# A graph layer and a slice mixer on one core: held units contracted early, mixer weights through DRAM, slice tiles beside half units

## The chip, the cores and the metric

One core of a Trainium2 chip runs the program. The metric is the device time of one execution in microseconds (us). Engines are named as in the profile: PE multiplies matrices, DVE, ACT and POOL work on vectors, and SP only issues transfers (DMA). A wait on a semaphore holds up everything behind it on its engine.

## The reference, cut to what matters

```python
A_hat = adj + eye                                  # adj is 8192 x 8192, 268 MB
d = sum(A_hat, axis=1) ** -0.5
x = x + relu((d[:, None] * A_hat * d[None, :]) @ (layernorm(x) @ W.T))      # x is 8192 x 128
xn = layernorm(x)
fx, xm = xn @ W_fx.T, xn @ W_x.T                   # 8 heads of 64
sw = softmax((xm @ W_slice.T + b_slice) / temp)    # 8192 rows, 8 heads x 64 slices
st = (fx^T sw per head) / (sum of sw + 1e-5)       # 64 slice tokens of 512
ot = hydra(st)                                     # the mixer: in_w, conv, scan, fcD, norm, out_w
x = x + (sw @ ot per head) @ out_w.T + out_b
```

Output row I needs the degree of every column J that it is summed over, so a block of `adj` left of or on the diagonal can be used at its first reading, when the degrees of its columns are known. A block right of the diagonal must be kept or read again.

## The kernel before, in words

**Blocks and pieces.** `adj` is cut into 8 by 8 blocks of 1024 by 1024. A *row* K is a row of blocks, a *unit* is one half h (512 rows) of a block, and a *piece* is half a unit, 1.05 MB, one slot of a ring of five (`raw`). `plan_readings` lists all pieces in order, and the place of every contraction on PE. A slot is loaded anew once its piece has been taken by all its readers.

**First reading, rows 0 to 7, 32 pieces each.** Pieces of kind N only add to the degrees: ACT sums one half (L1025), DVE the other (L1227). In rows 0 to 3 a unit to be contracted is kind P: SP loads it (L681), PE turns it in eight *flips* (L768) that ACT and DVE copy out (L1041, L1190). In rows 4 to 7 it is kind C: POOL loads it in four transfers (L1658) in a layout that DVE turns by one stream transpose per piece (L1206); ACT and DVE sum it (L1029, L1231). Turned units lie in three buffers (`turned`), each of which is free when its unit has been contracted. The units of block (K, K+1) of rows 0 to 2 are *held*, in two places (the later one is `late`), until the degrees of row K+1 are known. A contraction is 8 steps (w), 16 matmul records (L792), into one of four accumulators `acc`.

**The end of a row.** After the last piece DVE sums the degrees, PE adds them up (`degrees`, L823 to L837), ACT takes the root (L1063), DVE scales the row's features (L1299, L1303). Then the two *diagonal* units of the row can be contracted. ACT copies finished sums out of `acc` (`save_sums`, L1071) at a piece count set by `saves`. `LEAD` says how many N pieces stand at a row's start.

**PE's order.** `TensorOrder` writes it out: flips of a new unit with the steps of a waiting one between them; a unit is contracted earlier only where its buffer is wanted.

**Mixer weights.** From row 5 on SP loads 17 weight pieces (L655), PE transposes them (L801), ACT copies them into `late` (L1054). At that row's start SP waits until ACT has taken all of row 4 (`W_ROW`, L693).

**SP's queue** is one list. In row 4, past ten pieces, it waits for the contraction of the last held unit and of the last flipped one before it stores nothing more and loads supports and x (L639, L628).

**Second reading.** 50 units of kind C, in two turned buffers; the third holds the slices' work. Beside it run the *tiles* of the slices, 128 rows each. Tile k on PE (`slice_step`): transpose into `bank_a` (L876), logits of tile k-1 (L884 to L886), the sums of tile k-5 (L891). Between them ACT copies the high part (L1110), DVE subtracts for the low part (L1431), adds the bias and takes the minimum, ACT exponentiates (L1117), DVE inverts the sum (L1450), POOL multiplies (L1701). The transpose of tile k waits until DVE has done the low part of tile k-1. `tile_steps` gives each unit one tile or two: 13 of the 47 units have two. DVE does a unit's tiles two units later, behind both stream transposes of that unit, and the first of these waits for PE to end the unit whose buffer it takes. Half rows that are finished pass `finish` (L867) on PE.

**The tail** after the last unit: four tiles, the mixer, and the output.

## Time and profile before

| | us |
|---|---|
| median of 3 runs | 1701.11 (1698.99 to 1702.73) |
| the profiled execution | 1700.89 |
| its span in the trace | 1699.2 |
| PE busy | 1341.2 |
| DVE busy | 1103.4 |
| end of the first reading (root of row 7's degrees) | 952.8 |
| last step of the second reading | about 1533 |

A busy PE counts its matmuls at their modelled lengths; a stretch in which PE ran at the lower granted clock counts longer. Idle time matters only where somebody waits for that engine. The first reading is best read row by row, from one root of the degrees (L1063) to the next: 111.1, 202.7, 309.0, 442.2, 563.6, 685.7, 815.3 and 952.8 us.

### The profile page before, as it was taken

To read this page: it belongs to the slowest core of one execution; us is meant where nothing else is said; L and a number is where in the kernel's file an instruction comes from. 1 tells how busy PE (TensorE), PEld (TensorE's weight loads), DVE (VectorE), ACT (ScalarE), POOL (GpSimd) and SP (SyncE) were. 2 spreads that over 40 slices of the span, in tenths; PEclk is the share of its full clock that TensorE was granted. 3 is DMA by queue.
4 is the path that set the end of the run, shared out by engine and by line. 5 is a ranking of instruction groups with operands and counts; after the bars stand their busy time and mean duration, and the time that the engine had idled before them with its cause. 6 is when DMAs were issued, how large, how long until landed. Compare 5 with 4: busy or idle time off the path is not lost. (4 is left out here: it accounts for less than half of the span.)

```text
span 1699.2 us, 15037 instructions
## 1 busy us (share of the span) xinstructions
PE 1341.2 (79%) x3962; PEld 693.2 (41%) x3962; DVE 1103.4 (65%) x1452; ACT 715.2 (42%) x2745; POOL 765.4 (45%) x1002
## 2 busy tenths in 40 slices
PE   1337889598966786996799587989988999995698
PEld 1234555355422333442344243444444444442454
DVE  5666765535569597787399467666656576665544
ACT  2555554434435455555356103444343444344211
POOL 1000000000435464676287445788787888753101
PEclk9957899799988898898799789989999999997679
DMA  7999997958999999899599746777777777748555
GB/s 295 407 367 394 358 350 305 339 188 306 286 262 272 317 289 311 260 291 289 149 287 291 217 143 197 223 229 232 227 234 220 229 225 235 215 130 173 112 119 154
DMA packets 226100, 430.13 MB, mean 253 GB/s; under 512 B 72392, under 2 KB 122696, under 8 KB 226016
## 3 DMA queue, kind: packets, MB, share of 16 engines
q0 software_dynamic: 119040, 219.01, 44.8%
q1 hardware_dynamic: 106976, 210.17, 36.0%
q8 instruction: 32, 0.52, 0.1%
q14 instruction: 52, 0.43, 0.1%
HBM read 405.20 MB, written 23.07 MB: 252 GB/s over the span
## 5 line engine op out<-in xcount | busy, mean ns | idle before, releaser
L792 PE MATMUL acc<-turned,store 128*128 128x512 f32 x1952 | 913.5, 616 | 38.7 <-DVE turned L1206 18.9
L1658 POOL DMA_DIRECT2D raw<-in_adj x816 | 580.6, 719 | 675.0 <-ACT x_in L1025 435.4
L1206 DVE STREAM_TRANSPOSE turned<-raw 128x2048 f32<-128x2048 f32 x204 | 464.6, 2297 | 215.7 <-PE acc L792 215.7
L792 PEld LDWEIGHTS acc<-turned,store 128*128 128x128 f32 x1952 | 376.9, 200 | 468.6 <-issue 440.6
L1227 DVE TENSOR_REDUCE part_n<-raw 128x1 f32<-128x1024 f32 x152 | 183.9, 1217 | 155.1 <-DMA raw<-in_adj 154.2
L1025 ACT ACTIVATE x_in<-raw 128x1024 f32<-128x1024 f32 x140 | 147.9, 1056 | 194.1 <-DMA raw<-in_adj 168.8
L1117 ACT ACTIVATE turned<-turned,neg_mx 128x64 f32<-128x64 f32 x512 | 170.4, 338 | 94.6 <-POOL turned L1701 94.6
L1029 ACT ACTIVATE store<-raw 128x256 f32<-128x256 f32 x336 | 135.3, 404 | 110.7 <-DMA raw<-in_adj 87.1
L768 PE MATMUL bank_ab<-ident,raw 128*128 128x128 f32 x556 | 101.2, 319 | 70.4 <-DMA raw<-in_adj 39.2
L768 PEld LDWEIGHTS bank_ab<-ident,raw 128*128 128x128 f32 x556 | 88.0, 199 | 127.7 <-issue 53.2
L1231 DVE TENSOR_REDUCE part_c<-raw 128x3 f32<-128x768 f32 x104 | 97.4, 937 | 32.3 <-DMA raw<-in_adj 31.8
L1117 ACT ACTIVATION_READ_ACCUMULATOR turned<-turned,neg_mx 128x1 f32 x512 | 98.0, 191 | 0.0
L1701 POOL TENSOR_TENSOR turned<-turned,rden 128x512 f32<-128x512 f32 x64 | 67.0, 1046 | 52.0 <-DVE rden L1450 40.7
L891 PE MATMUL bank_ab<-turned,store 128*128 128x512 f32 x128 | 79.6, 711 | 10.0 <-POOL turned L1701 10.0
L768 PE MATMUL bank_c<-ident,raw 128*128 128x128 f32 x276 | 49.5, 309 | 45.8 <-DMA raw<-in_adj 39.8
L1110 ACT ACTIVATE xnT<-bank_ab 128x128 fp32r<-128x128 f32 x64 | 17.7, 276 | 159.3 <-PE bank_c L886 151.8
L1707 POOL TENSOR_TENSOR turned<-turned 128x512 f32<-128x512 f32 x64 | 81.7, 1276 | 5.0
L768 PEld LDWEIGHTS bank_c<-ident,raw 128*128 128x128 f32 x276 | 43.2, 197 | 73.9 <-DMA raw<-in_adj 41.5
L876 PE MATMUL bank_ab<-ident,store 128*128 128x128 f32 x64 | 19.7, 307 | 62.2 <-DVE xnT L1431 62.2
L1128 ACT ACTIVATE nat<-bank_d,dcol 128x128 f32<-128x128 f32 x64 | 18.3, 368 | 119.0 <-PE bank_d L867 119.0
L1029 ACT ACTIVATION_READ_ACCUMULATOR store<-raw 128x1 f32 x336 | 62.8, 187 | 0.0
L1001 PE MATMUL acc<-turned,nat 128*128 128x512 f32 x128 | 60.1, 615 | 0.7 <-ACT nat L1173 0.7
(247 smaller groups left out, 1178.1 us busy)
## 6 DMA issues: line engine op xcount, KB each, us to landing
raw<-in_adj POOLq DMA_DIRECT2D x816, 256.0 KB, 6.1
raw<-in_adj SPq DMA_DIRECT2D x152, 1024.0 KB, 8.1
sw_dram<-turned SPq DMA_DIRECT2D x64, 256.0 KB, 4.0
raw<-sw_dram SPq DMA_DIRECT2D x64, 256.0 KB, 7.5
x_in<-in_x SPq DMA_DIRECT2D x16, 256.0 KB, 3.1
out_x<-turned POOLq DMA_DIRECT2D x16, 256.0 KB, 4.1
x_in<-in_L_ffn_hy_in_w SPq DMA_DIRECT2D x9, 256.0 KB, 6.7
store<-in_x SPq DMA_DIRECT2D x4, 512.0 KB, 7.9
```

The source lines that it names most:

```text
L768: ins = pe.transpose(flip_bank(g)[:, at:at + P], src, ident[:, :])
L792: ins = pe.matmul(acc[b][:, :], support(u.J, u.kind)[:, w, :], columns(u)[:, w, :], start=(u.first and w == 0), stop=(u.last and w == NW - ...
L891: pe.matmul(bank_b[:, :], xn[:, q % XN, :], sw[:, q % 2, :], start=(q == 0), stop=(q == TILES - 1), skip_group_check=True).then_inc(tt_don ...
L1025: act.activation(junk_of(p, None), raw[:, p.slot, 0:BK], ACT.Copy, accum_out=part_n[:, p.K % 2, T4 * p.h + 2 * p.r, p.J:p.J + 1]).then_inc ...
L1029: ins = act.activation(junk_of(p, u), raw[:, p.slot, u * WC:(u + 1) * WC], ACT.Copy, accum_out=part_c[:, p.K % 2, UP * (2 * p.h + p.r) + u ...
L1117: ins = act.activation(expd[:, q % 2, h * G:(h + 1) * G], logit[:, q % 2, h * G:(h + 1) * G], ACT.Exp, scale=-1.0, bias=neg_mx[:, q % 2, h ...
L1206: dve.transpose(columns(u)[:, :, p.r * PR:(p.r + 1) * PR].rearrange("p w (u q) -> p u w q", q=Q), raw[:, p.slot, :].rearrange("p (u w q) - ...
L1227: dve.tensor_reduce(part_n[:, p.K % 2, T4 * p.h + 2 * p.r + 1, p.J:p.J + 1], raw[:, p.slot, BK:2 * BK], AX.X, ALU.add).then_inc(piece_v, 1)
L1231: dve.tensor_reduce(part_c[:, p.K % 2, at + ACT_U:at + UP, p.J:p.J + 1], raw[:, p.slot, :].rearrange("p (u c) -> p u c", c=WC)[:, ACT_U:UP ...
L1658: pool.dma_start(raw[Q * a:Q * (a + 1), p.slot, :], src).then_inc(g_in[p.slot], 16)
L1701: pool.tensor_tensor(s3, expd[:, q % 2, :].rearrange("p (h g) -> p h g", h=H), rden[:, q % 2, :].unsqueeze(2).to_broadcast([P, H, G]), ALU ...
L1707: pool.tensor_tensor(sw_sum, sw_sum, sw[:, q % 2, :], ALU.add).then_inc(sw_done.sem, 1)
```

## The change

It moves work; almost nothing is computed otherwise.

1. *Held units at once.* In rows 0 to 3, after the degrees of a row, the held units and all but two of the diagonals (in row 0 both) are contracted before the next row's flips begin.
2. *Mixer weights.* They are loaded in rows 0 and 1, one behind every second piece from piece 9 on, transposed in `bank_d`, copied to a buffer, and stored to DRAM by SP eight pieces later in chunks of 512 bytes. After the contraction of row 7's diagonals one transfer of 3.98 MB brings them all back into `late`.
3. *Diagonals in their place.* `late` is thus free in rows 4 to 7 and takes their diagonal units. The three turned buffers are left to the others.
4. *Row starts.* Rows 4 to 7 begin with two N pieces and not six; the wait at the start of row 5 is gone; SP's long wait of row 4 comes four pieces later; `saves` in rows 5 to 7 at ten pieces and not six.
5. *Half units and two banks.* Tiles are spread over half units, on every engine. The transposes go to `bank_a` and `acc[3]` in turn, the second reading sums into three accumulators, and the transpose of tile k waits for the low part of tile k-2.

```diff
+LEAD_C = 2
+WEIGHTS = 17
+W_FROM = 9
...
-        for item in sums[:LEAD] + spread(keep + below, sums[LEAD:]) + [("C", h, K) for h in range(2)]:
+        lead = LEAD if K < FLIPPED else LEAD_C
+        for item in sums[:lead] + spread(keep + below, sums[lead:]) + [("C", h, K) for h in range(2)]:
+            if K <= 1:
+
+                while weights < WEIGHTS and W_FROM + 2 * weights < ring.n:
+                    order.items.append(("weight", weights, K - 1))
...
+            elif J == K >= FLIPPED:
+                take(u, ("held", 1, h))
...
-        order.degrees(K)
-        if K < blocks - 2:
+        order.degrees(K, weights)
+        if K < FLIPPED:
+
             order.waiting += held_before + diagonal
+            for _ in range(len(order.waiting) - 2 if held_before else 2):
+                order.contract()
         else:
 
-            carried = held_before + diagonal
...
-            u = Unit(I, h, J, J == start, J == blocks - 1, (f + 2) % 4, "C")
+            u = Unit(I, h, J, J == start, J == blocks - 1, (f - 2) % 3, "C")
             i = len(second)
             second.append((f, *ring.unit(u)))
-            take(u, ("turned", min(third) if i == 0 else (i + seq) % 2))
...
-    tile_steps = [[] for _ in range(U2)]
+
+    tile_steps = [[] for _ in range(2 * U2)]
     for k in range(IN_STEP):
-        tile_steps[STEP0 + k * (U2 - STEP0) // IN_STEP].append(k)
+        tile_steps[2 * STEP0 + k * 2 * (U2 - STEP0) // IN_STEP].append(k)
...
+        w_raw = [support(J, kind).rearrange("p (a t) d -> p a (t d)", a=2)[:, i] for J, kind in ((2, "P"), (0, "C"))
+                 for i in range(2)]
+        w_out = [support(J, kind).rearrange("p (a t) d -> p a (t d)", a=2)[:, i] for J, kind in ((3, "P"), (1, "C"))
+                 for i in range(2)]
...
+        xT = (bank_a, acc[3])
...
-        W_ROW = 5
-        hosts = [u.m for row in first_plan[W_ROW:] for u in row_units(row) if u.J < u.K][T4:]
-
-        turn_after = {hosts[i]: i for i in range(len(units))}
-        copy_after = {hosts[i + 2]: i for i in range(len(units))}
-        load_after = {hosts[i]: i for i in range(2, len(units))}
...
-            return K if K >= FLIPPED and done == 16 else K + 1 if K + 1 < FLIPPED and done == 8 else None
+            return K if K >= FLIPPED and done == 16 else K + 1 if K + 1 < FLIPPED and done == 20 else None
...
-                at.setdefault(18 if K - 2 in HELD else 6, []).append(K - 1)
+                at.setdefault(18 if K - 2 in HELD else 10, []).append(K - 1)
...
+            def store_w(u):
+                k, dst = units[u][2], units[u][3]
+                sp.wait_ge(c_copied, u + 2)
+                sp.dma_start(dst, w_out[u % 4].rearrange("p (t k) -> p t k", t=T4)[:, :, 0:k]).then_inc(w_stored[u % 4], 16)
...
-                if K == W_ROW:
-
-                    sp.wait_ge(piece_a, row[0][1][0].n)
-                    load_w(0)
-                    load_w(1)
...
+                        if p.n in weight_with:
+                            load_w(weight_with[p.n])
+                        if p.n - 8 in weight_with:
+                            store_w(weight_with[p.n - 8])
...
-                    if reached(10) and K == FLIPPED:
+                    if reached(14) and K == FLIPPED:
...
+            sp.wait_ge(mm_done, m_first)
+            sp.dma_start(late[:, 0:W_SIZE], late_dram[:, 0:W_SIZE]).then_inc(w_back, 16)
...
-                            pe.wait_ge(fin_sums, f - 3)
+                            pe.wait_ge(fin_sums, f - 2 if f > 4 else 1)
...
+            def weight(w, K):
+                k = units[w][2]
+                pe.wait_ge(w_landed[w % 4], 16 * (w // 4 + 1))
+                if w >= 1:
+                    pe.wait_ge(c_copied, w + 1)
+                if K >= 0:
+                    wait_step(pe, deg_a, "sqrt", K)
...
+                    ins = pe.transpose(bank_d[:, t * P:t * P + k], w_raw[w % 4][0:k, t * P:(t + 1) * P], ident[0:k, 0:k])
...
-                    if k >= 1:
-                        pe.wait_ge(xtl_done, k)
-                    pe.transpose(bank_a[:, 0:P], xn[:, k % XN, :], ident[:, :]).then_inc(xt_done, 1)
+                    if k >= 2:
+                        pe.wait_ge(xtl_done, k - 1)
+                    elif k == 1:
+
+                        pe.wait_ge(fin_sums, 2)
+                    pe.transpose(xT[k % 2][:, 0:P], xn[:, k % XN, :], ident[:, :]).then_inc(xt_done, 1)
...
+                    hi, lo = xnT_hi[q % 2], xnT_lo[q % 2]
...
+                    if v is u and w == NW // 2 - 1:
+                        for k in tile_steps[2 * i]:
+                            slice_step(k)
...
+            def copy_weight(w):
+                copy_flips_before(weight_at[w])
+                if w >= 4:
+                    act.wait_ge(w_stored[w % 4], 16 * (w // 4))
+                k = units[w][2]
+                copy_c(w + 1, w_out[w % 4].rearrange("p (t k) -> p t k", t=T4)[:, :, 0:k],
+                       bank_d[:, :].rearrange("p (t k) -> p t k", t=T4)[:, :, 0:k])
...
+                    if p.r == 0 and i >= 2:
+                        for k in tile_steps[2 * i - 4]:
+                            slice_logits(k)
+                            slice_rows(k)
...
-                if i + 2 < U2:
-                    for p in second_plan[i + 2][2]:
-                        load(p)
-                if i >= 2:
-                    for k in tile_steps[i - 2]:
-                        slice_step(k)
-            for k in tile_steps[U2 - 2]:
-                slice_step(k)
-            for k in tile_steps[U2 - 1][:-1]:
+                for r in range(2):
+                    if i + 2 < U2:
+                        load(second_plan[i + 2][2][r])
+                    if i >= 2:
```

**PE at the start of row 3.** The last row of degrees (L823, L837; after: L866, L880), then the flips (bank_ab and bank_c from raw) and the contractions (acc; "late" is the held unit's buffer). Before:

```order
L823 MATMUL bank_d<-low,row_st 128x8
L837 MATMUL bank_d<-nsum,ident 128x8
L768 MATMUL bank_ab<-ident,raw 128x128 x8
L792 MATMUL acc<-late,store 128x512
L768 MATMUL bank_c<-ident,raw 128x128 x4
L792 MATMUL acc<-late,store 128x512
L768 MATMUL bank_ab<-ident,raw 128x128 x4
L792 MATMUL acc<-late,store 128x512
L768 MATMUL bank_ab<-ident,raw 128x128 x4
```

After:

```order
L866 MATMUL bank_d<-low,row_st 128x8
L880 MATMUL bank_d<-nsum,ident 128x8
L829 MATMUL acc<-late,store 128x512 x16
L805 MATMUL bank_ab<-ident,raw 128x128 x8
L829 MATMUL acc<-turned,store 128x512
L805 MATMUL bank_c<-ident,raw 128x128 x4
L829 MATMUL acc<-turned,store 128x512
L805 MATMUL bank_ab<-ident,raw 128x128 x4
L829 MATMUL acc<-turned,store 128x512
```

Both held units (16 matmuls from `late`) now stand ahead of the first flip; the flips then go with the next unit.

**SP from row 4 to row 6.** `raw<-in_adj` are pieces, `store<-sup_dram` and `store<-in_x` supports and x, `x_in<-in_L_ffn_hy_in_w` weights. Before:

```order
L665 DMA raw<-in_adj 128x2x1024 x29
L633 DMA sup_dram<-store 128x1024
L639 DMA store<-sup_dram 32x8x128 x8
L628 DMA store<-in_x 32x8x128 x4
L665 DMA raw<-in_adj 128x2x1024 x5
L655 DMA x_in<-in_L_ffn_hy_in_w 128x512 x2
L665 DMA raw<-in_adj 128x2x1024 x6
L628 DMA store<-in_x 32x8x128 x4
L665 DMA raw<-in_adj 128x2x1024
```

After:

```order
L696 DMA raw<-in_adj 128x2x1024 x18
L659 DMA sup_dram<-store 128x1024
L665 DMA store<-sup_dram 32x8x128 x8
L654 DMA store<-in_x 32x8x128 x4
L696 DMA raw<-in_adj 128x2x1024 x11
L654 DMA store<-in_x 32x8x128 x4
L696 DMA raw<-in_adj 128x2x1024 x6
```

The weights are gone from between the pieces. The wait before the second batch of supports stands behind more pieces of row 4.

**PE in the second reading, a unit that has two tiles.** L876 (after: L915) is the transpose of a tile, L884 to L886 (L922 to L924) the logits of the tile before, L891 (L929) the sums of an older one. Before, the end of the unit and both its tiles:

```order
L891 MATMUL bank_ab<-turned,store 128x512
L876 MATMUL bank_ab<-ident,store 128x128
L884 MATMUL bank_c<-W_log_hi,xnT 128x512
L885 MATMUL bank_c<-W_log_hi,xnT 128x512
L886 MATMUL bank_c<-W_log_lo,xnT 128x512
L891 MATMUL bank_ab<-turned,store 128x512
L792 MATMUL acc<-turned,store 128x512 x8
```

After, from the end of the first tile, which stands after the unit's fourth step:

```order
L929 MATMUL bank_ab<-turned,store 128x512
L829 MATMUL acc<-turned,store 128x512 x4
L915 MATMUL acc<-ident,store 128x128
L922 MATMUL bank_c<-W_log_hi,xnT 128x512
L923 MATMUL bank_c<-W_log_hi,xnT 128x512
L924 MATMUL bank_c<-W_log_lo,xnT 128x512
L929 MATMUL bank_ab<-turned,store 128x512
L829 MATMUL acc<-turned,store 128x512 x8
```

Four steps of the contraction now stand between two tiles; the second transpose writes `acc`.

## Rows read from the trace of the kernel before

**Rows 1.** The page's first line.
```profile
span 1699.2 us, 15037 instructions
```

**Rows 2.** Windows: stretch, length, busy PE, PEld, DVE, ACT, POOL, PEclk, DMA share, GB/s.
```profile
0.00:202.70 202.70, 98.11 (x426) 71.43 (x426) 130.01 (x224) 99.11 (x179) 6.46 (x22) 0.82 0.94 362
202.70:309.00 106.30, 93.97 (x389) 56.58 (x388) 66.83 (x100) 53.83 (x101) 0.00 (x0) 0.92 0.85 326
309.00:442.20 133.20, 106.54 (x420) 62.02 (x420) 62.78 (x74) 53.97 (x100) 2.91 (x4) 0.90 0.75 275
442.20:563.60 121.40, 87.28 (x195) 39.39 (x196) 85.53 (x95) 57.69 (x231) 53.84 (x76) 0.85 0.95 282
563.60:685.70 122.10, 94.60 (x223) 42.98 (x222) 93.54 (x100) 62.92 (x266) 72.78 (x103) 0.88 1.01 308
685.70:815.30 129.60, 107.55 (x287) 51.12 (x288) 100.53 (x102) 71.99 (x322) 88.82 (x126) 0.90 1.00 277
815.30:952.80 137.50, 117.46 (x271) 52.72 (x270) 107.61 (x106) 64.51 (x306) 90.80 (x128) 0.91 0.87 246
952.80:1533.00 580.20, 512.54 (x1309) 248.37 (x1310) 369.41 (x529) 208.93 (x1093) 414.95 (x508) 0.92 0.69 209
```

**Rows 3.** The same view, two stretches that differ in the size of a transfer's pieces.
```profile
50.00:100.00 50.00, 16.25 (x71) 13.16 (x72) 30.34 (x33) 25.82 (x47) 0.00 (x0) 0.79 1.02 404
1533.00:1560.00 27.00, 12.44 (x37) 6.73 (x35) 14.44 (x31) 11.39 (x60) 5.96 (x6) 0.76 1.11 203
```

**Rows 4.** Timeline of ACT: start, length, instruction, idle before it; row 3, row 7.
```profile
313.69 1.06 ACT L1025 ACTIVATE x_in<-raw 128x1024 f32<-128x1024 f32 x1 [1.41 <-DMA raw<-in_adj]
316.25 1.06 ACT L1025 ACTIVATE x_in<-raw 128x1024 f32<-128x1024 f32 x1 [1.41 <-DMA raw<-in_adj]
...
922.17 0.42 ACT L1029 ACTIVATE store<-raw 128x256 f32<-128x256 f32 x1 [1.51 <-DMA raw<-in_adj]
925.78 0.42 ACT L1029 ACTIVATE store<-raw 128x256 f32<-128x256 f32 x1 [1.51 <-DMA raw<-in_adj]
```

**Rows 5.** Timeline of PE, starts of rows 2 and 3.
```profile
216.40 1.12 PE L768 MATMUL bank_c<-ident,raw 128*128 128x128 f32 x4 [3.01 <-DMA raw<-in_adj]
...
321.39 1.97 PE L768 MATMUL bank_ab<-ident,raw 128*128 128x128 f32 x8 [12.47 <-DMA raw<-in_adj]
```

**Rows 6.** Timelines of SP's queue and of ACT, row 4.
```profile
473.43 1.86 SPq L628 DMA_DIRECT2D store<-in_x  x4
...
486.62 1.06 ACT L1025 ACTIVATE x_in<-raw 128x1024 f32<-128x1024 f32 x1 [20.66 <-DMA raw<-in_adj]
```

**Rows 7.** Waits of SP's queue (total, times, longest); timeline of DVE, row 7.
```profile
SPq L655 <- PE bank_c L801: 162.8, 14, 46.1
SPq L655 <- ACT junk L1029: 34.6, 1, 34.6
...
824.44 2.31 DVE L1206 STREAM_TRANSPOSE turned<-raw 128x2048 f32<-128x2048 f32 x1 [11.93 <-PE acc L792]
845.72 2.31 DVE L1206 STREAM_TRANSPOSE turned<-raw 128x2048 f32<-128x2048 f32 x1 [13.59 <-PE acc L792]
```

**Rows 8.** Waits of PE; timelines of PE and DVE in the second reading.
```profile
PE bank_ab L876 <- DVE xnT L1431: 62.2, 16, 7.2
...
1217.08 7.03 PE L792 MATMUL acc<-turned,store 128*128 128x512 f32 x16
1223.98 0.48 PE L884 MATMUL bank_c<-W_log_hi,xnT 128*128 128x512 f32 x1
1229.68 0.45 PE L876 MATMUL bank_ab<-ident,store 128*128 128x128 f32 x1 [3.89 <-DVE xnT L1431]
1230.18 0.79 PE L884 MATMUL bank_c<-W_log_hi,xnT 128*128 128x512 f32 x1
...
1224.22 4.51 DVE L1206 STREAM_TRANSPOSE turned<-raw 128x2048 f32<-128x2048 f32 x2 [1.19 <-PE acc L792]
1229.25 0.28 DVE L1431 TENSOR_TENSOR xnT<-bank_ab,xnT 128x128 fp32r<-128x128 f32 x1
```

More of the change, by code:

```diff
@@ L137, in flip, with degrees @@
             self.matmul(now, w)
-    def degrees(self, K):
-        self.items.append(("degrees", K, len(self.items)))
+    def degrees(self, K, weights):
+        self.items.append(("degrees", K, weights))
 def plan_readings(blocks, ring):
@@ L150, in plan_readings @@
     held_before = []
+    weights = 0
     def take(u, buf):
@@ L189, in plan_readings @@
         first.append(row)
-        order.degrees(K)
-        if K < blocks - 2:
+        order.degrees(K, weights)
+        if K < FLIPPED:
             order.waiting += held_before + diagonal
+            for _ in range(len(order.waiting) - 2 if held_before else 2):
+                order.contract()
         else:
-            carried = held_before + diagonal
+            carried = diagonal
         held_before = held
-    third = {b for b in range(TURNED)} - {u.buf[1] for u in diagonal}
     for f in range(2, 2 * blocks):
@@ L383, in gnn_slice_ffn @@
         x_landed = [sem(f"x_landed{i}") for i in range(2)]
-        w_landed = [sem(f"w_landed{i}") for i in range(2)]
+        w_landed = [sem(f"w_landed{i}") for i in range(4)]
+        w_stored = [sem(f"w_stored{i}") for i in range(4)]
+        w_back = sem("w_back")
         c_filled = sem("c_filled")
@@ L594, in gnn_slice_ffn @@
         first_units = {u for row in first_plan for u in row_units(row)}
+        weight_with = {W_FROM + 2 * w: w for w in range(WEIGHTS)}
+        weight_at = {o[1]: i for i, o in enumerate(pe_order) if o[0] == "weight"}
         degrees_at = {o[1]: i for i, o in enumerate(pe_order) if o[0] == "degrees"}
@@ L730, in _ @@
             load_x(1)
+            sp.wait_ge(mm_done, m_first)
+            sp.dma_start(late[:, 0:W_SIZE], late_dram[:, 0:W_SIZE]).then_inc(w_back, 16)
             work = [(last_unit[f - 2] + 3, 0, f) for f in range(2, FB)]
[L733 removed]
+            work += [(j // 2 + 5, 1, k) for j in range(2 * U2) for k in tile_steps[j]]
             for _, kind, k in sorted(work):
@@ L815, in _, with degrees @@
             wait_step(pe, set_v, "blog_sum")
-            def degrees(K):
+            def degrees(K, weights):
                 if K >= 1:
                     wait_step(pe, deg_a, "sqrt", K - 1)
+                if weights:
+                    pe.wait_ge(c_copied, 1 + weights)
                 if K < FLIPPED:
@@ L854, in _ @@
                     flip(u, i)
+                elif kind == "weight":
+                    weight(u, i)
                 else:
                     matmul(u, i)
-                    if i == NW - 1:
-                        turn_weights_after(u)
             def finish(f):
@@ L1086, in _ @@
                         copy_flips(p.n)
+                        if p.n - 3 in weight_with:
+                            copy_weight(weight_with[p.n - 3])
                         done += 1
-                    if u and u.m in copy_after:
-                        w = copy_after[u.m]
-                        if w == 0:
-                            act.wait_ge(mm_done, max(v.m for v in all_units if v.buf[0:2] == ("held", 1)) + 1)
-                        k, dst = units[w][2], units[w][3]
-                        copy_c(w + 1, dst, bank_c[:, :].rearrange("p (t k) -> p t k", t=T4)[:, :, 0:k])
             degree_root(NB - 1)
@@ L1395, in finish_sums @@
                     had = natural(rows[:, f, :]) if K < FLIPPED else streamed(rows[:, f, :])
-                    for to, new, before in zip(natural(row_st[:, :]), streamed(acc[(f + 2) % 4][:, :]), had):
+                    for to, new, before in zip(natural(row_st[:, :]), streamed(acc[(f - 2) % 3][:, :]), had):
                         ins = dve.tensor_tensor(to, new, before, ALU.add)
```

138 lines of the change are left out of this document (68 added, 70 removed).

## The prediction

> **What bounds the kernel now.** I read the windows first, cut at the roots of the row degrees, then the timelines of the engines that wait, and the waits last. The terms below are worked out against the profiled execution: 1700.9 us, of which 1699.2 are its span [rows 1]; the median of the runs shown is 1701.1, so nothing has to be shifted.
>
> The windows fall into four parts [rows 2]. Rows 0 and 1 have the DMA engines at 0.94 and PE at 98 of 203 us: transfers bound them. Rows 2 and 3 show PE at 94 of 106 and 107 of 133 us with DMA at only 0.85 and 0.75: PE's order bounds them. Rows 4 to 7 are at 0.95, 1.01, 1.00 and 0.87 of the DMA engines, and nobody is full the whole time. The second reading, 580 us, has PE at 513 us and DMA at 0.69: PE bounds it, and at a mean granted clock of 0.92.
>
> What a piece costs in transfer is the distance of two ACT starts that both waited for one: 316.25 - 313.69 = 2.56 us for a natural piece, 925.78 - 922.17 = 3.61 us for a piece of kind C [rows 4]. With 32 pieces a row (4: 12 natural and 20 C; 5: 8 and 24; 6: 4 and 28; 7: 32 C) transfer alone needs 82 us for a natural row and 103, 107, 111 and 116 us for rows 4 to 7. They took 121.4, 122.1, 129.6 and 137.5 us, rows 2 and 3 took 106.3 and 133.2 [rows 2]. These differences are what the change can reach in the first reading.
>
> **Part by part.**
>
> **Weights in rows 0 and 1: +24 us.** 3.98 MB are loaded there, and 3.98 MB stored, which is new. A stretch of large pieces has share 1.02 at 404 GB/s, so 2.5 us per MB; a stretch that reads many 512-byte pieces has 1.11 at 203 GB/s, so 5.5 us per MB [rows 3]. Loads: 10 us. Stores: 10 to 22 us; I take 18, near the second, as their chunks are of that size. Of the 28 us some lie in time that the DMA engines have free: 0.06 of 203 us is 12 us [rows 2], mostly ahead of the first piece, so I take off 4. Range: +8 to +32. PE's 68 transposes and ACT's 17 copies are covered by idle time (PE 98 and ACT 99 of 203 us). New waits: SP waits for ACT's copy before each store, with the next pieces behind it; the copy comes three pieces after its weight and the store eight, so five pieces, 13 us, lie between. PE waits for each weight with the flips behind it; The degrees' matmuls of rows 0 and 1 wait for the copies.
>
> The Trainium skill (DMA: Bandwidth & Descriptors, Specifications) puts the smallest transfer at full rate at 512 B. By that the stores would cost 10 us and the sum would be 8 us lower. The second stretch above, in which L681 reads the slices' weights back in such pieces, speaks against it, so the row decides.
>
> **Held units at once: -15.5 us.** At the start of row 3 PE has nothing to do for 12.47 us until the first flip's piece lands; at the start of row 2 for 3.01 us [rows 5]. Now a unit (7.03 us, [rows 8]) in row 2 and two in row 3 fill these gaps and are gone from between the later flips. PE is what the ring's slots wait for there, and the transfer floor of 82 us is far, so the gain is not hidden. Bounds: 0, if the flips' latency holds the ring anyway, and 15.5.
>
> **SP's queue in row 4: -10 us.** SP ends its wait for the last flipped unit at 473.43, then issues x and the next piece; that piece reaches ACT at 486.62 after an idle 20.66 us [rows 6]. Moved four pieces back, the wait ends before the piece behind it could be used. But with two N pieces ahead and not six, the first C unit that needs a diagonal's buffer comes three natural pieces earlier: 3 x 2.56 = 7.7 us of DMA work less is at hand while PE works through the held units and diagonals. 20.7 - 7.7 = 13; I take 10. Bounds: 0 and 20.7.
>
> **Rows 5 to 7: -41.5 us.** They lie 389.2 - 334 = 55 us above their transfer floors. Part of this is weights: SP stood 162.8 us behind PE's transposes and once 34.6 us for ACT at the start of row 5 [rows 7], with natural pieces queued behind; the bytes themselves are 10 us. Part is buffers: at the start of row 7 DVE waits 11.93 and 13.59 us for a contraction that frees one [rows 7], as two of three hold diagonals. Both go. What is late next is PE: 16 units x 6.9 = 110 us between the roots of rows 6 and 7, and it runs some 20 us at the lower clock there; so not all 55 but three quarters. Bounds: -18 (only row 7's idle share, 0.13 x 137.5, as rows 5 and 6 have none) and -55.
>
> **Second reading: -20 us.** In a unit with two tiles PE waits for DVE's low part: 62.2 us in 16 waits, 3.9 each, 13 of them in such units [rows 8]. DVE first does both stream transposes, 4.51 us, from the end of the contraction (1224.22), then the low part (1229.25). Cut in halves, one transpose, 2.25 us, stands ahead of it. But then the matmul of the logits waits, not the transpose: 0.3 + 2.25 + 0.28 + some 0.15 from the unit's end gives 2.7 us after the transpose. 13 x 1.2 = 16 us. The other 13 neighbouring halves reach over a unit's end: both transposes and the low part, 4.5 + 0.3 us, beside 1.7 us of tile and 3.4 of contraction: they just fit. After such a wait PE runs at the lower of its two levels, 1.2 and not 2.4 GHz: the same matmul takes 0.79 and not 0.48 us [rows 8]; a granted 0.92 over 580 us is 93 us at that level. I give 4 us for less of it. Bounds: -60 (all waits) and the third rival. The reload of 3.98 MB (10 us at the rate above) lies in a window with 0.31 x 580 = 180 us of free DMA time; three accumulators are enough, as half rows end two units before their bank is wanted: both 0. Without this cover they cost 10 us.
>
> The tail: 0. Sum: 24 - 15.5 - 10 - 41.5 - 20 = -63, so 1638 us.
>
> **The rivals.**
>
> *The second reading gives nothing* (20 in 100): the neighbouring halves that just fit begin to wait, and take back what the shorter waits give. For it: their margin is 0.3 us. Against: DVE has 211 us idle there. 1658 us.
>
> *Rows 4 to 7 are bound by transfers now* (14 in 100): the shares of 0.95 to 1.01 mean what they say, and pieces freed earlier only queue. Row 4 gives nothing and rows 5 to 7 give 18: 1638 + 10 + 23.5 = 1672 us. Against: pieces of kind C landed 3.61 us apart in row 7 while its share was 0.87. The Trainium skill (DMA: Bandwidth & Descriptors, Issuing engines are not separate DMA queues) has all issuers' transfers interleave on the same 16 engines; the trace agrees, with 1.01 where SP and POOL both load.
>
> *Slower* (7 in 100): every pair of neighbouring halves waits as two tiles in one unit do now. There are 26 such pairs in the place of 13 units. The price of one is 3.9 us and, by the lower clock, 93 / 2 / 13 = 3.6 us more. 26 x 7.5 is 98 us over today's; with the -43 of the first reading, 1755 us. It decides from 19 such waits on (6 x 7.5 = 45). Against: two transposes now stand between halves of one unit, not four.
>
> *The front queue* (4 in 100): SP's waits for copies in rows 0 and 1 chain with loads, stores and flips, 2.6 us more for each of 17 stores and 17 loads: +88, 1726 us.
>
> **How the numbers follow.** The forecast has 50 in 100. 5 are left for better than 1585 (row 4 at 20.7, rows 5 to 7 at 55, the second reading at 60: 1574). The range 1585 to 1690 takes in the first two rivals and both at once (1692, nearly). The forecast's own range is 1610 to 1665. A measurement of this kernel can tell 0.2%, 3.4 us, from no change. Faster: 87 in 100. Within it: 3. Slower: 10, of which 7 and a part of the front queue.
>
> **What would show it.** Right: the root of row 1's degrees some 24 us later, row 3 some 12 shorter, no ACT wait of 20 us in row 4, rows 5 to 7 at 112 to 120 us each with starts of C pieces near 3.6 us apart, and in the second reading 13 waits of PE near 2.7 us at the logits in place of those at the transposes. Wrong: rows 0 and 1 longer by over 35 us, DVE still waiting over 10 us at row starts, or waits at the logits in more than 19 places.

## The result, and the profile after

The changed kernel takes 1660.49 us (median of 4 runs, 1657.67 to 1663.77), the kernel before 1700.05 us beside it: a ratio of 0.977 (95% interval 0.974 to 0.980), 40 us faster. The forecast was 1638 us. Sign and range were right, the size was not: 40 us of the expected 63 came.

Windows of the changed kernel, cut at the roots of the row degrees, at the last contraction and at the end; columns and stretches as in [rows 2]:

```profile
0.00:229.20 229.20, 116.05 (x494) 85.83 (x494) 130.19 (x224) 106.41 (x197) 6.44 (x22) 0.73 0.94 355
229.20:338.90 109.70, 93.68 (x388) 56.78 (x388) 66.69 (x100) 53.72 (x100) 0.00 (x0) 0.92 0.83 316
338.90:454.50 115.60, 103.39 (x421) 59.91 (x420) 62.80 (x74) 53.89 (x99) 4.30 (x6) 0.97 0.86 318
454.50:580.30 125.80, 82.61 (x192) 37.36 (x192) 85.40 (x95) 57.87 (x230) 59.80 (x86) 0.85 0.96 285
580.30:693.10 112.80, 88.30 (x207) 39.94 (x208) 93.30 (x99) 60.92 (x260) 70.69 (x101) 0.89 1.03 302
693.10:806.70 113.60, 101.77 (x239) 46.58 (x240) 102.39 (x104) 66.50 (x309) 83.25 (x119) 0.94 1.04 289
806.70:929.70 123.00, 114.49 (x271) 51.87 (x270) 104.71 (x105) 64.37 (x305) 90.27 (x128) 0.96 0.98 276
929.70:1497.60 567.90, 505.19 (x1315) 242.32 (x1315) 366.93 (x529) 208.20 (x1093) 414.42 (x508) 0.95 0.74 224
1497.60:1658.30 160.70, 121.83 (x441) 67.53 (x441) 86.79 (x125) 42.20 (x155) 34.78 (x36) 0.79 0.57 135
```

Against [rows 2], stage by stage, with what the prediction gave each (the second reading ends here with its last contraction, at 1533.4 us before and 1497.6 after):

| stage | before | after | measured | forecast |
|---|---|---|---|---|
| rows 0 and 1 | 202.7 | 229.2 | +26.5 | +24 |
| row 2 | 106.3 | 109.7 | +3.4 | -3 |
| row 3 | 133.2 | 115.6 | -17.6 | -12.5 |
| row 4 | 121.4 | 125.8 | +4.4 | -10 |
| rows 5 to 7 | 389.2 | 349.4 | -39.8 | -41.5 |
| second reading | 580.6 | 567.9 | -12.7 | -20 |
| tail | 165.8 | 160.7 | -5.1 | 0 |

Row 4 and row 2 account for 21 of the 22 us that are missing; the misses of the other stages nearly cancel.

Row 4, timelines of SP's queue, DVE, ACT and PE in the changed kernel (start, length, instruction, idle before it), and DVE's line of before that belongs to ACT's in [rows 6]:

```profile
480.54 8.35 SPq L665 DMA_DIRECT2D store<-sup_dram  x8
489.37 5.86 SPq L654 DMA_DIRECT2D store<-in_x  x4
...
477.23 2.31 DVE L1248 STREAM_TRANSPOSE turned<-raw 128x2048 f32<-128x2048 f32 x1 [10.72 <-PE acc L829]
512.22 1.22 DVE L1269 TENSOR_REDUCE part_n<-raw 128x1 f32<-128x1024 f32 x1 [10.56 <-DMA raw<-in_adj]
...
512.22 1.06 ACT L1065 ACTIVATE x_in<-raw 128x1024 f32<-128x1024 f32 x1 [11.62 <-DMA raw<-in_adj]
...
487.11 27.73 PE L829 MATMUL acc<-turned,store 128*128 128x512 f32 x64 [3.05 <-ACT store L1119]
```

```profile
486.62 1.22 DVE L1227 TENSOR_REDUCE part_n<-raw 128x1 f32<-128x1024 f32 x1 [14.68 <-DMA raw<-in_adj]
```

ACT has no wait of 20 us any more, as forecast, but the wait is not gone. At the same place of SP's queue, behind supports and x, ACT now waits 11.62 us and DVE 10.56, where they waited 20.66 [rows 6] and 14.68. A second wait has come up. At 477.23 DVE has waited 10.72 us for PE to contract a diagonal of row 3 whose buffer the second C unit wants. At 512.22 it has waited 10.56 us for a natural piece whose issue stood behind the supports (8.35 us) and x (5.86 us) in SP's queue. PE's waits in row 4, before, then after:

```profile
PE bank_d L829 <- DVE nat L1289: 16.9, 1, 16.9
PE acc L792 <- ACT store L1071: 14.9, 1, 14.9
```

```profile
PE bank_d L872 <- DVE nat L1331: 25.2, 1, 25.2
PE acc L829 <- DVE turned L1248: 13.1, 2, 12.5
PE acc L829 <- ACT store L1119: 3.1, 1, 3.1
```

PE's wait for ACT's save fell from 14.9 to 3.1 us, but PE got nothing from it: it waits 12.5 us for a turned unit instead, and 25.2 in the place of 16.9 for the row's last sums. The row also moves more. 285 GB/s over 125.8 us are 35.85 MB, 282 over 121.4 were 34.23 [rows 2], while row 5 moves 34.1 MB in the place of 37.6. So a part of row 5's loading now lies in row 4, and the two rows together fell by 4.9 us, from 243.5 to 238.6.

PE's waits in the window of the second reading (total, times, longest), then PE and DVE around one of them:

```profile
PE bank_c L922 <- DVE turned L1480: 41.9, 25, 3.2
...
1198.96 0.27 PE L915 MATMUL bank_ab<-ident,store 128*128 128x128 f32 x1
1202.38 0.79 PE L922 MATMUL bank_c<-W_log_hi,xnT 128*128 128x512 f32 x1 [3.14 <-DVE turned L1480]
...
1199.23 2.31 DVE L1248 STREAM_TRANSPOSE turned<-raw 128x2048 f32<-128x2048 f32 x1 [0.89 <-PE acc L829]
1201.47 0.25 DVE L1473 TENSOR_TENSOR xnT<-acc,xnT 128x128 fp32r<-128x128 f32 x1
1201.65 0.67 DVE L1480 TENSOR_TENSOR turned<-bank_c,b_log 128x512 f32<-128x512 f32 x1
```

The waits at the transposes [rows 8] are gone. PE now waits at the logits, for DVE's bias add of the tile before (L1480), which reads the one bank that the logits go to. The reader can follow the 3.14 us: the unit ends, only then may DVE's transpose begin (1199.23), and the tile work of the unit's middle stands behind it.

### The profile page after: what moved, and what is told of

It is laid out like the page before. It is cut to its first block and busy times, and to the rows that moved or that the text cites. A ratio compares the mean times of both kernels' runs of the same rounds, so it can differ in the third digit from the quotient of the medians.

```text
span 1658.3 us, 15068 instructions
## 1 busy us (share of the span) xinstructions
PE 1327.3 (80%) x3962; PEld 688.1 (41%) x3962; DVE 1099.2 (66%) x1452; ACT 714.1 (43%) x2745; POOL 763.9 (46%) x1002
## 5 line engine op out<-in xcount | busy, mean ns | idle before, releaser
L829 PE MATMUL acc<-turned,store 128*128 128x512 f32 x1824 | 846.1, 611 | 25.1 <-DVE turned L1248 15.4
L1248 DVE STREAM_TRANSPOSE turned<-raw 128x2048 f32<-128x2048 f32 x188 | 429.7, 2294 | 203.0 <-PE acc L829 203.0
L829 PEld LDWEIGHTS acc<-turned,store 128*128 128x128 f32 x1824 | 348.9, 197 | 422.1 <-issue 411.0
L1065 ACT ACTIVATE x_in<-raw 128x1024 f32<-128x1024 f32 x152 | 160.5, 1056 | 193.1 <-DMA raw<-in_adj 167.1
L1069 ACT ACTIVATE x_in<-raw 128x256 f32<-128x256 f32 x416 | 167.6, 404 | 157.9 <-DMA raw<-in_adj 119.9
L929 PE MATMUL bank_ab<-turned,store 128*128 128x512 f32 x128 | 76.9, 688 | 3.8 <-POOL turned L1748 3.5
L1069 ACT ACTIVATION_READ_ACCUMULATOR x_in<-raw 128x1 f32 x416 | 77.6, 187 | 0.0
L1737 POOL TENSOR_TENSOR rstd<-mvx,half 128x4 f32<-128x4 f32 x16 | 16.5, 1030 | 123.9 <-DVE mvx L1462 123.9
L829 PE MATMUL acc<-late,store 128*128 128x512 f32 x160 | 71.3, 604 | 1.9 <-DVE store L1345 1.9
L922 PE MATMUL bank_c<-W_log_hi,xnT 128*128 128x512 f32 x64 | 32.6, 509 | 49.9 <-DVE turned L1480 47.4
L805 PE MATMUL bank_c<-ident,raw 128*128 128x128 f32 x276 | 52.0, 320 | 15.5 <-ACT store L1081 8.3
## 6 DMA issues: line engine op xcount, KB each, us to landing
late_dram<-store SPq DMA_DIRECT2D x15, 256.0 KB, 10.7
```

The source lines that it names most:

```text
L805: ins = pe.transpose(flip_bank(g)[:, at:at + P], src, ident[:, :])
L829: ins = pe.matmul(acc[b][:, :], support(u.J, u.kind)[:, w, :], columns(u)[:, w, :], start=(u.first and w == 0), stop=(u.last and w == NW - ...
L929: pe.matmul(bank_b[:, :], xn[:, q % XN, :], sw[:, q % 2, :], start=(q == 0), stop=(q == TILES - 1), skip_group_check=True).then_inc(tt_don ...
L1065: act.activation(junk_of(p, None), raw[:, p.slot, 0:BK], ACT.Copy, accum_out=part_n[:, p.K % 2, T4 * p.h + 2 * p.r, p.J:p.J + 1]).then_inc ...
L1069: ins = act.activation(junk_of(p, u), raw[:, p.slot, u * WC:(u + 1) * WC], ACT.Copy, accum_out=part_c[:, p.K % 2, UP * (2 * p.h + p.r) + u ...
L1248: dve.transpose(columns(u)[:, :, p.r * PR:(p.r + 1) * PR].rearrange("p w (u q) -> p u w q", q=Q), raw[:, p.slot, :].rearrange("p (u w q) - ...
```

## The experiments

Each edit is made on the changed kernel. Every kernel was also cut into stages by the same roots; us, from one profiled execution each:

| kernel | rows 0, 1 | 2 | 3 | 4 | 5 to 7 | second reading | tail |
|---|---|---|---|---|---|---|---|
| changed kernel | 229.2 | 109.8 | 115.6 | 125.8 | 349.4 | 567.8 | 160.8 |
| e1, DVE's order | 227.8 | 108.8 | 114.7 | 124.1 | 351.6 | **568.1** | 158.8 |
| e9b, POOL's order | 225.7 | 107.1 | 115.1 | 124.7 | 350.0 | **569.1** | 158.4 |
| e9, both orders | 225.8 | 110.1 | 113.9 | 125.3 | 349.8 | **525.6** | 158.3 |
| e7, whole units | 225.0 | 109.6 | 120.2 | 128.6 | 350.3 | **581.2** | **165.2** |
| e2, one early unit | 230.1 | **106.4** | 114.7 | 125.6 | 349.2 | 571.0 | 161.0 |
| e6, x later | 225.2 | 108.1 | 113.3 | **120.7** | 350.4 | 571.0 | 159.2 |
| e3, lead of six | 226.5 | 107.7 | 120.1 | **122.1** | **358.5** | 570.5 | 159.1 |
| e8, diagonals in turned buffers | 227.1 | 109.6 | 115.0 | 127.2 | **399.6** | 576.5 | 160.2 |
| e11, both older | 230.1 | 106.5 | 114.9 | 127.1 | **383.9** | 576.0 | 159.1 |
| e5a, stored twice | **237.9** | 107.2 | 114.0 | 126.9 | 348.4 | 570.4 | 159.1 |
| e5b, second store in 2 KB runs | **238.9** | 108.7 | 117.9 | 124.9 | 351.4 | 570.8 | 159.2 |
| e10, e9 with e2 and e6 | 229.5 | **107.3** | 116.4 | **122.6** | 348.9 | **528.3** | 160.2 |

A stage whose code an edit does not touch shows what an execution varies by: 225 to 230 us in rows 0 and 1, 106.5 to 110.1 in row 2, 113 to 120 in row 3, 124 to 129 in row 4, 348 to 352 in rows 5 to 7, 568 to 571 in the second reading (576 in e8 and e11, in which row 7's diagonals lie in the turned buffers when it begins; why that costs 5 us was not taken apart). Only what lies outside these is read as an effect.

**e1: DVE's tile work ahead of its transposes**

```diff
                 for p in pieces:
+                    if p.r == 0 and i >= 2:
+                        for k in tile_steps[2 * i - 4]:
+                            slice_logits(k)
+                            slice_rows(k)
                     dve.wait_ge(g_in[p.slot], p.landed)
                     turn(p)
-                    if p.r == 0 and i >= 2:
-                        for k in tile_steps[2 * i - 4]:
+                    if p.r == 0 and i >= 3:
+                        for k in tile_steps[2 * i - 3]:
                             slice_logits(k)
                             slice_rows(k)
...
-                if i >= 2:
-                    for k in tile_steps[2 * i - 3]:
-                        slice_logits(k)
-                        slice_rows(k)
```

> Of the changed kernel, VectorE alone is ordered anew in the second reading: the tile work of a unit's first half (low part, bias, minimum) stands ahead of the first stream transpose of the unit two later, that of its second half between that unit's two transposes. Theory A, the waits at the logits (47.4 us in 29 places, 1.6 each) are VectorE's order: a middle tile's work stands behind a transpose that cannot begin before the end of that very unit, while VectorE idles 4 to 5 us. Then the waits of 3.14 us go, of 47 us under 12 are left, the second reading falls from 567.9 to 528 to 540 us and the whole to 1620 to 1633 us. Theory B, the tile chain is bound by GpSimd and ScalarE (ScalarE's exponentials waited 187 us for GpSimd): VectorE then only waits earlier, for the high part of ScalarE, the transposes behind it start later, and the second reading stays within 5 us of 567.9, the whole 1655 to 1664 us.

Ratio to before 0.978 (0.975 to 0.981), as the changed kernel's; the second reading stayed at 568.1 us. Its waits of PE, then POOL and PE around one of the new ones:

```profile
PE bank_ab L929 <- POOL turned L1748: 28.1, 10, 4.4
PE bank_c L922 <- DVE turned L1480: 12.9, 8, 2.1
...
1201.58 1.03 POOL L1737 TENSOR_TENSOR rstd<-mvx,half 128x4 f32<-128x4 f32 x1 [9.08 <-DVE mvx L1462]
1205.48 1.05 POOL L1748 TENSOR_TENSOR turned<-turned,rden 128x512 f32<-128x512 f32 x1
...
1206.59 2.07 PE L929 MATMUL bank_ab<-turned,store 128*128 128x512 f32 x2 [3.28 <-POOL turned L1748]
```

Theory A was right that the order makes the waits: 41.9 us fell to 12.9. It was wrong on their worth, and theory B had the time: 28.1 us of waits for POOL came in their place, of which the changed kernel shows none there. The rows show how: POOL stood 9.08 us for DVE's statistics of a half row (L1737), with its transfers and the next tile's weights queued behind, and PE waited for those weights. DVE also waits earlier, as theory B said: 103.8 us for ACT's high part in this window, 10.0 in the changed kernel. That POOL is too busy, which B took for the bound, is what e9 tests.

**e9 and e9b: POOL's root behind the unit's transfers and tile work**, with e1's edit (e9) and without it (e9b)

```diff
             for i in range(U2):
-                for f in range(FB):
-                    if last_unit[f] + 3 == i:
-                        roots(f)
...
                         for k in tile_steps[2 * i - 4 + r]:
                             slice_step(k)
+                for f in range(FB):
+                    if last_unit[f] + 3 == i:
+                        roots(f)
```

> The kernel with VectorE's tile work moved ahead, in which PE's waits for VectorE at the logits had fallen to 12.9 us, waits of 28.1 us for GpSimd's weights had come up and the second reading had stayed at 568.1 us; here GpSimd's reciprocal root of a half row (L1737, which waited 15 times for VectorE's statistics, 109.7 us in all) is moved behind that unit's transfers and tile work. Theory A, GpSimd's queue behind that wait is what took over: PE's waits for the weights fall under 8 us, its waits for tile work under 20 us in all, and the second reading to 530 to 548 us, the whole to 1615 to 1636 us. Theory B, GpSimd is too full to catch up (5.7 us of issues and 3.1 us of tile work per unit of some 12): the waits only move, and the second reading stays at 560 to 570 us.

> Of the changed kernel, GpSimd's root of a half row is moved behind that unit's transfers and tile work, and VectorE's order is left as it is. Theory A, both had to go: PE's waits at the logits for VectorE stay at 35 to 42 us and the second reading at 555 to 568 us, while VectorE's order alone gave nothing and both together 42 us. Theory B, GpSimd's wait alone held it: the second reading falls to 525 to 545 us.

e9: ratio 0.953 (0.950 to 0.957), second reading 525.6 us, 42 less and 4 below the band that theory A gave. e9b: ratio 0.976 (0.972 to 0.980), second reading 569.1 us, 1 above theory A's band. Windows of the second reading with PE's waits, e9 first, then e9b:

```profile
925.00:1450.50 525.50, 492.30 (x1315) 239.04 (x1315) 367.19 (x529) 209.18 (x1093) 414.87 (x508) 0.96 0.80 242
PE bank_c L922 <- DVE turned L1480: 12.8, 8, 2.1
```

```profile
922.70:1491.70 569.00, 507.18 (x1315) 244.15 (x1315) 367.58 (x529) 209.14 (x1093) 413.64 (x508) 0.95 0.74 223
PE bank_c L922 <- DVE turned L1480: 41.0, 25, 3.2
```

Theory A held in kind both times, and POOL was not too busy. Each order alone gives nothing, both together 42 us: two queues hold the same chain of tiles, and whichever is left sets it. PE's idle time went from 62.7 to 33.2 us and its busy time from 505.2 to 492.3, at a granted clock of 0.96.

**e7: tiles behind whole units, with the two banks kept**

```diff
-        tile_steps[2 * STEP0 + k * 2 * (U2 - STEP0) // IN_STEP].append(k)
+        tile_steps[2 * (STEP0 + k * (U2 - STEP0) // IN_STEP) + 1].append(k)
```

> Of the changed kernel, the tiles stand behind whole units of the second reading again, as before the change (13 units with two tiles), but keep the two banks and two buffers of the change. Theory A, the halves gave the second reading its 13 us: the logits of the second tile in a unit wait for its low part, which stands behind both stream transposes (4.5 us), 13 waits of some 4 us in the place of 25 of 1.6; the second reading is 576 to 584 us (567.8 of the changed kernel, 580.7 before), the whole 1668 us on a chip where the changed kernel takes 1658. Theory B, the second bank gave it, as the next transpose no longer waits: the second reading stays within 4 us of 568.

Ratio 0.986 (0.983 to 0.989). Window and PE's waits of its second reading:

```profile
933.50:1514.70 581.20, 510.78 (x1312) 248.63 (x1312) 369.06 (x529) 208.15 (x1093) 414.10 (x508) 0.92 0.72 217
PE bank_c L922 <- DVE turned L1480: 52.0, 12, 6.5
```

Theory A: the second reading is back at 581 us (580.6 before), and the tail at 165.2 (165.8 before). The second bank by itself moved the waits and removed none: in this window 54.6 us stood at the transposes before, 52.0 stand at the logits here. The half units gave the 13 us here and the 5 us of the tail.

**e2: one early unit in row 2**

```diff
-            for _ in range(len(order.waiting) - 2 if held_before else 2):
+            for _ in range(len(order.waiting) - (3 if K == 1 else 2) if held_before else 2):
```

> Of the changed kernel, one unit and not two is contracted at the start of row 2; all else is as it is. Theory A, the second early unit is missing later: the unit K2 h0 J0 is flipped with no contraction between its groups, so PE waits for ScalarE's and VectorE's copies (7.0 + 3.3 + 2.0 us of such waits in row 2 against 4.2 + 2.0 before). Then row 2 falls from 109.8 to 105 to 107 us, the waits for copies of 12.3 us halve, and the whole to 1657 us. Theory B, row 2 is longer because x of row 3 and the supports' store now stand in the middle of the row (from the 14th piece on): row 2 stays within 1 us of 109.8, the 6-us gap between the landings of its pieces 13 and 14 too, and the whole at 1660 us.

Ratio 0.981 (0.978 to 0.985). PE's waits in row 2, of the changed kernel, then of e2:

```profile
PE bank_ab L805 <- ACT turned L1081: 7.0, 5, 3.0
PE bank_c L805 <- ACT store L1081: 3.3, 1, 3.3
```

```profile
PE bank_ab L805 <- ACT turned L1081: 4.3, 5, 2.1
PE bank_c L805 <- DMA raw<-in_adj: 2.7, 1, 2.7
```

The changed kernel contracts two units before the first flip, and then flips K2 h0 J0 with nothing beside it. With one kept back, all waits of row 2 for ACT's copies fall from 12.6 to 8.4 us (10.5 to 12.9 in the ten other kernels with two early units, 8.0 in e10), and the wait of [rows 5] for the first piece returns, 2.7 us. The mechanism is there, but worth less than expected: they did not halve, and the row's 106.4 us lie a tenth below what it varies by, so its length does not prove the gain. The whole is no shorter than the changed kernel's 0.977.

**e6: x of row 4 loaded at the 22nd piece and not the 14th**

```diff
-            return K if K >= FLIPPED and done == 16 else K + 1 if K + 1 < FLIPPED and done == 20 else None
+            return K if K >= FLIPPED and done == (26 if K == FLIPPED else 16) else K + 1 if K + 1 < FLIPPED and done == 20 else None
...
-                    if reached(14) and K >= FLIPPED:
+                    if reached(22 if K == FLIPPED else 14) and K >= FLIPPED:
```

> Of the changed kernel, the loading of row 4's x is moved from its 14th piece to its 22nd, and VectorE's and ScalarE's work on it from the 16th to the 26th piece. SyncE issues it in 5.9 us after the 8.4 us of two supports' loads, and the natural pieces 14 and 15 of row 4 stand behind both. Theory A, SyncE's queue sets row 4's middle: these two pieces land 6 us earlier, VectorE's idle 10.6 us there falls to 4 to 5, and row 4 falls from 125.8 to 119 to 121 us, the whole to 1655 us. Theory B, row 4 is bound by its bytes: they come later instead, row 4 stays within 2 us of 125.8. Theory C, the norm at the 26th piece delays the row's end: row 4 rises by 3 to 6 us.

Ratio 0.977 (0.973 to 0.981); row 4 took 120.7 us, outside what it varies by. SP's queue and DVE in row 4, and its window:

```profile
508.01 2.08 SPq L654 DMA_DIRECT2D store<-in_x  x4
498.96 1.22 DVE L1269 TENSOR_REDUCE part_n<-raw 128x1 f32<-128x1024 f32 x1 [5.08 <-DMA raw<-in_adj]
446.70:567.40 120.70, 83.12 (x191) 37.45 (x192) 85.49 (x95) 57.85 (x230) 59.77 (x85) 0.88 0.99 294
```

Theory A: the wait of 10.56 us became 5.08, the row 5 us shorter. With a share of 0.99 its transfers now fill the row. The total does not resolve 5 us of 1660.

**e3: a lead of six natural pieces; e8: diagonals in the turned buffers; e11: both**

```diff
-LEAD_C = 2
+LEAD_C = 6
...
-            elif J == K >= FLIPPED:
-                take(u, ("held", 1, h))
```

> Of the changed kernel, six natural pieces and not two lead rows 4 to 7, as before the change. Theory A, the short lead costs row 4: its second C unit waits 10.7 us on VectorE for a diagonal of row 3 to be contracted. Then row 4 falls from 125.8 to 116 to 120 us and rows 5 and 6 rise by up to 3 us each, the whole 1652 to 1658 us. Theory B, row 4 is bound by its transfers (share 0.96): what is not waited for at its start is waited for behind the supports' loads, row 4 stays within 2 us of 125.8, and the whole within 3 us of 1660. Theory C, the short lead is what gave rows 5 to 7 their 40 us: rows 5 to 7 rise by over 15 us together and the whole is over 1670 us.

> Of the changed kernel, the diagonals of rows 4 to 7 lie in the three turned buffers again, as before the change, all else as it is. Theory A, the buffers are half of the 40 us that rows 5 to 7 gained: VectorE waits at the starts of rows 5, 6 and 7 for contractions that free a buffer (11.9 and 13.6 us at row 7 before the change); rows 5, 6 and 7 rise by 4 to 10 us each, the whole by 15 to 28 us. Theory B, the weights' absence from these rows gave it all: rows 5 to 7 rise by under 3 us each, the whole by under 6 us.

> Of the changed kernel, rows 4 to 7 have both their older lead of six natural pieces and their diagonals in turned buffers; what is left of the change in rows 5 to 7 is that no weights are loaded and turned there. Theory A, the weights' absence is a part of the gain: rows 5 to 7 take 355 to 375 us together (389.2 before, 349.4 changed). Theory B, the buffers with the short lead are all of it: 382 to 395 us. Rows 4 and 3 as with the lead of six alone (122 and 120 us).

Ratios: e3 0.985 (0.982 to 0.988), e8 1.011 (1.009 to 1.013), e11 1.003 (1.001 to 1.005). Rows 5 to 7 make a square:

| | diagonals held | diagonals turned |
|---|---|---|
| lead of two | 349.4 | 399.6 |
| lead of six | 358.5 | 383.9 |

The wait of DVE for a buffer in rows 5 to 7, in the changed kernel, e8 and e11:

```profile
DVE turned L1248 <- PE acc L829: 19.3, 8, 10.6
```

```profile
DVE turned L1246 <- PE acc L827: 70.7, 9, 16.4
```

```profile
DVE turned L1246 <- PE acc L827: 63.0, 9, 15.4
```

e11 against 389.2 us before: without weights in these rows, but with the older lead and buffers, rows 5 to 7 gain 5 us. Row 4 loses as much, so rows 4 to 7 take 511.0 us in e11 and 510.6 before. So theory B, near the edge of its band: of the 40 us the place for the diagonals gives 25, the short lead behind it 9, and all else 5. Neither is a gain by itself to be added: at a lead of two the place is worth 50, and without the place the short lead loses 16. For e8 theory A was right in kind and half in size: 50 us and not 15 to 28. e3 matched none of its three: row 4 fell by 3.7 us, row 5 alone rose by 10 (112.8 to 122.7). The trace shows where row 5's 10 us went, ACT first, then POOL:

```profile
607.66 0.60 ACT L1119 ACTIVATE store<-acc 128x512 f32<-128x512 f32 x1 [10.58 <-PE acc L829]
614.52 0.60 ACT L1119 ACTIVATE store<-acc 128x512 f32<-128x512 f32 x1 [6.27 <-PE acc L829]
...
617.75 16.94 POOL L1705 DMA_DIRECT2D raw<-in_adj  x24 [16.48 <-ACT nat L1069]
```

The save stands at ten pieces. With six of them natural, ACT reaches it 10.58 us before PE has ended those sums (no such wait at this save in the changed kernel), and POOL waits 16.48 us for the slots that ACT has not yet read. So the lead's 9 us belong to lead and `saves` together, and e11, which has both at these values, shows the same wait of 10.7 us; no run on the changed kernel has the older lead with the older `saves`. In e11 row 4 took 127.1 and not 122 us, so the lead shortens row 4 only where the diagonals are held.

**e5a and e5b: each weight stored twice**, the second time in runs of 512 bytes (e5a, to a tensor laid out as `late_dram`) or 2048 (e5b, to `again_dram[:, u, :, 0:k]`, in which a weight's four parts are adjacent)

```diff
                 sp.dma_start(dst, w_out[u % 4].rearrange("p (t k) -> p t k", t=T4)[:, :, 0:k]).then_inc(w_stored[u % 4], 16)
+                sp.dma_start(units_again[u], w_out[u % 4].rearrange("p (t k) -> p t k", t=T4)[:, :, 0:k])\
+                    .then_inc(w_stored[u % 4], 16)
```

> Of the changed kernel, each weight is stored twice to DRAM in rows 0 and 1, the second time to a tensor of its own in the same runs of 512 bytes: 3.98 MB more. Theory A, 512-byte runs cost about the 5.5 us per MB read for the stretch with such pieces: rows 0 and 1, 229.2 us together, rise by 16 to 24 us. Theory B, stores of such runs cost what large ones cost (2.5 us per MB): they rise by 7 to 12 us.

> The same doubled stores, the second of each in runs of 2048 bytes (of four adjacent 512-byte parts). Theory A: rows 0 and 1 rise by 7 to 12 us, half of what the 512-byte runs cost. Theory B: as much as with 512-byte runs, within 3 us.

Ratios 0.983 (0.981 to 0.986) and 0.984 (0.980 to 0.987). Windows of rows 0 and 1, e5a, then e5b:

```profile
0.00:237.80 237.80, 117.70 (x494) 87.76 (x494) 130.20 (x224) 106.33 (x196) 6.44 (x22) 0.73 0.96 359
```

```profile
0.00:238.90 238.90, 116.57 (x494) 86.25 (x494) 130.36 (x224) 106.42 (x197) 6.44 (x22) 0.86 0.95 357
```

Eleven kernels without the doubling took 227.5 us on average. 3.98 MB more cost 10.4 us in short runs and 11.4 in long ones, 2.6 and 2.9 us per MB: theory B. The trace shows the two lengths: 19640 packets under 2 KB in e5a's window, 12984 in e5b's, 11688 in the changed kernel's. As these rows vary by 5 us, the difference of 1 us says nothing.

**e10: e9 with e2's and e6's edits**

> That kernel with one early unit at row 2 (3.4 us less in row 2 when alone) and the later loading of row 4's x (5.1 us less in row 4 when alone). If the pieces add up, rows 2 and 4 take 106.4 and 120.7 us and the whole is 8.5 us below the kernel with GpSimd's root moved: 1607 to 1628 us if the second reading fell to 530 to 548, 1645 to 1650 us if it did not. If they don't, row 3 or 5 takes back what rows 2 and 4 gave (rows 3 and 5 of 117 to 120 us in the place of 115.6 and 112.8).

Ratio 0.950 (0.948 to 0.951), 1612 us: the fastest kernel here, 3% below the changed one. Rows 2 and 4 took 107.3 and 122.6 us, in the direction expected but less than alone; whether it beats e9 (0.953) these intervals do not settle.

## Why the prediction was right or wrong, step by step

- **Weights, +24: right in sum by luck, wrong in two of its terms.** The stores were put at 18 us, because a stretch that reads 512-byte pieces moved half as many bytes per us as one with large pieces [rows 3]. e5a shows 10.4. The Trainium skill (DMA: Bandwidth & Descriptors, Specifications) has 512 B as the smallest transfer at full rate. e5a's 2.6 us per MB, beside 2.5 for large pieces [rows 3], agrees; the prediction decided against it. The stretch of [rows 3] was slow for another reason, which no run here separated. The 4 us taken off for free time of the DMA engines were wrong too: their share stayed at 0.94 [rows 2], so the free time was not used. Loads and stores at these rates make 20; the other 4 to 6 us (by the mean of 227.5 us, or by this execution) were not taken apart. The stores' 8 us too many, the 4 taken off and this rest nearly cancel.
- **Held units, -15.5: right for row 3, wrong for row 2.** The step counted the gap that an early unit fills and not the flip that is left without company. Row 3 starts without the wait of 12.47 us [rows 5] and gained 17.6. In row 2 the gap of 3.0 us went too, but PE's waits for ACT's copies rose from 6.2 to 12.6 us. The difference is the +3.4, though row 2 varies by as much between executions.
- **SP's queue, -10: the step that failed.** Its term of 20.7 us took ACT's whole wait for row length. The wait did not go: 11.62 us of it stand at the same place of SP's queue, for the pieces behind supports and x, and DVE's part of it fell only from 14.68 to 10.56. The step looked at when SP's wait ends, not at what SP then issues ahead of the next piece; e6 shows that the issues of x are 5 us of it. The lead, priced at 7.7 us, shows as 3.7 in e3. Nor was there room for 20.7: at a share of 0.95 [rows 2] some 6 us of 121.4 were free of transfers (an estimate), and the floor of 103 us left out all but the pieces. Between -10 and +4.4 lie 14.4 us. The issues of x are 5 of them, and the 1.6 MB that the row moves in addition are 5.6 at its 285 GB/s (an estimate); the rest is less than row 4 varies by.
- **Rows 5 to 7, -41.5: right in size and in the buffers, wrong on the weights, so the size is in part luck.** SP's 162.8 us behind the transposes [rows 7] looked like half of the cause. e11 gives them, and all else but lead and buffers, 5 us. Of the two long waits at row 7's start [rows 7], which were both to go, one of 10.6 us is left. The share of 1.03 and 1.04 in rows 5 and 6 shows the floor of the transfers close by.
- **Second reading, -20: right that the halves matter (e7), wrong in place and count.** Forecast were 13 waits of 2.7 us for the low part; there are 25 of 1.7 in the window, for the bias add of the tile before, which the step had left out. That is more than the 19 places from which the slower rival was to decide, and yet the stage became faster: the rival priced a wait at 3.9 us and 3.6 more for the lower clock, but the waits are 1.7 us each and the granted clock rose, from 0.92 to 0.95. Idle time fell by 5.0 us (67.7 to 62.7) and PE's busy time by 7.7: the forecast had 16 and 4. So 12.7 of 20 came, and in other shares. The 62.2 us in 16 waits were also too many for this stage: 54.6 in 13 lie in it, the other three in the tail.
- **Tail, 0:** 5.1 us came from the half units (e7).
- **The signs.** As forecast came the later root of row 1, the shorter row 3, no wait of 20 us of ACT in row 4, and rows 5 and 6 at 113 and 114 us (row 7 at 123, above its 120). Of the signs of being wrong, rows 0 and 1 did not show theirs. The other two did: waits at the logits in 25 places, and DVE waiting over 10 us early in rows 4 and 7 (10.72 and 10.6 us).
- **The rivals.** 1660 us is the number of the first, "the second reading gives nothing", but not its course: the second reading gave 13. The second rival, transfers that bind, fits row 4 only (0.96, and 0.99 in e6), not rows 5 to 7. The front queue did not come about: rows 0 and 1 rose by 26.5 us and not by 112.

## What to carry to other kernels

When the in-order queues of two engines hold the same chain, mending one shows no gain: read which wait takes its place, and mend that as well before giving up on the first. A wait for something that is due once in many steps belongs behind the other work of its step, not ahead of it. Work that hides another engine's latency is a stock: brought forward, it is missing later.

## What the hardware showed that was not expected

- SP's queue needed 5.86 us to issue the four transfers of x in the changed kernel and 2.08 us for the same four in e6, eight pieces later. The Trainium skill (DMA: Bandwidth & Descriptors, Issuing engines are not separate DMA queues) calls the time to initiate a transfer usually small beside the transfer itself. The trace agrees, with 1.56 us of the 14.6 from issue to landing (medians of the four). Still, the four together held up the pieces behind them by 5 us (e6).
- Stores in runs of 512 and of 2048 bytes cost the same within the noise (10.4 and 11.4 us, e5a and e5b), while a stretch of reads in pieces of 512 bytes had moved 203 GB/s at a share of 1.11 [rows 3]. L681 is there the load of the slices' weights; pieces of `adj` are loaded by L665. Why the reads were slower is open.
